# A fused state-space block with gated feed-forward: rows normalised from x by scale and bias, mixes from scaled copies, and each engine's tasks as one cycle

**Profile.** How to read it: one execution, slowest core, us unless ns; L and a number is a source line. 1 busy time by engine, 2 the same in 40 slices (tenths; PEclk the granted TensorE clock), 3 DMA queues, 4 the chain that set the end, 5 groups by cost and what they waited for, 6 DMA issues and landing times.

```text
span 376.5 us, 12510 instructions
## 1 busy us (share of the span) xinstructions
PE 319.4 (85%) x4356; PEld 234.2 (62%) x4356; DVE 327.9 (87%) x816; ACT 283.4 (75%) x657; POOL 226.2 (60%) x302
## 2 busy tenths in 40 slices
PE   0969698999898998899998989899998989898544
PEld 0746475757575766757685757667576757567343
DVE  2443989999999999999999999999999999897961
ACT  2566979888887979789788979798888889775400
POOL 4154765758586775757585866757575867644401
PEclk9987999999999999999999999999999999998965
DMA  7550000100000000000000000000000000001010
GB/s 218 168 173 25 0 4 2 30 1 27 7 2 28 0 28 0 28 2 28 0 0 28 0 28 0 28 0 28 0 28 0 0 28 0 28 1 31 2 30 28
DMA packets 17782, 9.95 MB, mean 26 GB/s; under 512 B 736, under 2 KB 17504, under 8 KB 17760
## 3 DMA queue, kind: packets, MB, share of 16 engines
q1 hardware_dynamic: 17760, 9.66, 8.6%
HBM read 5.46 MB, written 4.19 MB: 26 GB/s over the span
## 4 chain that ended last, share of the span: by engine, by line
PE 59%; issue 14%; ACT 11%; DVE 10%; POOL 3%; DMA 1%; SPq 1%; DVEq 1%; POOLq 0%; ACTq 0%
PE y_ps L288 8%; PE misc L336 8%; PE front L326 5%; PE bcast L258 5%; ACT L629 5%; DVE bcast L781 4%; PE front L436 4%; PE front L275 4%; PE front L344 4%; PE misc L315 3%; PE front L268 3%; PE front L428 3%; DVE masks L789 3%; PE front L303 2%; PE front L296 2%
## 5 line engine op out<-in xcount | busy, mean ns | idle before, releaser
L781 DVE TENSOR_TENSOR_SCAN bcast<-bcast,starts 128x384 f32<-128x384 f32 x128 | 118.9, 952 | 2.9 <-PE bcast L258 2.7
L789 DVE TENSOR_TENSOR masks<-bcast,g_all 128x384 f32<-128x384 f32 x128 | 67.1, 545 | 0.1
L664 POOL TENSOR_TENSOR xc<-x_all,mean 128x512 f32<-128x512 f32 x16 | 16.6, 1040 | 63.0 <-DVE q_all L770 63.0
L258 PE MATMUL bcast<-decay_rows,sel 128*128 128x384 bf16 x128 | 39.6, 330 | 11.3 <-DVE masks L789 8.9
L326 PE MATMUL front<-u_t,w_in 128*128 128x256 f32 x128 | 35.2, 402 | 12.2 <-ACT xn_t L529 12.2
L713 POOL TENSOR_TENSOR dtx<-xs,dt 128x256 f32<-128x256 f32 x64 | 37.4, 617 | 5.2 <-DVE dt L807 5.2
L288 PE MATMUL y_ps<-masks,dtx 64*32 64x128 f32 (+1 forms) x2048 | 34.7, 255 | 3.8 <-DVE masks L789 3.8
L670 POOL TENSOR_TENSOR rstd<-variances,minus_half 128x8 f32<-128x8 f32 x16 | 34.4, 2149 | 5.1 <-DVE variances L777 5.0
L258 PEld LDWEIGHTS bcast<-decay_rows,sel 128*128 128x128 bf16 x128 | 13.5, 106 | 38.4 <-DVE masks L789 23.8
L326 PEld LDWEIGHTS front<-u_t,w_in 128*128 128x128 f32 x128 | 22.9, 199 | 19.9 <-ACT xn_t L529 17.8
L261 PE MATMUL front<-u_t,w_in 128*128 128x512 f32 x64 | 34.6, 626 | 0.0
(11 more groups left out here) (132 smaller groups left out, 872.1 us busy)
## 6 DMA issues: line engine op xcount, KB each, us to landing
x_all<-x SPq DMA_DIRECT2D x16, 256.0 KB, 2.7
out<-x_all SPq DMA_DIRECT2D x16, 256.0 KB, 2.2
wraw<-weights SPq DMA_DIRECT2D x1, 644.0 KB, 4.0
sel<-selectors SPq DMA_DIRECT2D x1, 320.0 KB, 4.8
triangles<-bf_consts SPq DMA_DIRECT2D x1, 128.0 KB, 4.1
rowc<-rows SPq DMA_DIRECT2D x1, 76.0 KB, 3.8
eye<-identity SPq DMA_DIRECT2D x1, 64.0 KB, 2.2
colc<-cols SPq DMA_DIRECT2D x1, 6.5 KB, 3.3
```

Of the source, the lines that this page charges most:

```text
L258: mm(bcast[h % 2][:, 0:WIDE], sel_head[:, h, :], decay_rows[p][:, :], start=True, stop=True).then_inc(bcast_ps, 1)
L781: v.tensor_tensor_scan(bcast[h % 2][:, 0:WIDE], bcast[h % 2][:, 0:WIDE], starts[:, :, :].rearrange("p q i -> p (q i)"), 0.0, ALU.mult, ALU ...
L789: v.tensor_tensor(masks[:, h, :].rearrange("p (q i) -> p q i", q=SEQS), bcast[h % 2][:, 0:WIDE].rearrange("p (q i) -> p q i", q=SEQS), g_a ...
```

**Old kernel.**

| | before |
|---|---|
| median of 3 runs | 379.57 us (378.89 to 380.4) |
| profiled execution, its own time | 378.4 us |
| span of that profile | 376.5 us |
| TensorE / VectorE / ScalarE / GpSimd busy | 319.4 / 327.9 / 283.4 / 226.2 us |
| mean granted TensorE clock (share of full) | 0.965 |

**Task.**

```python
def _mamba2(u, W_in, b_in, A_log, D_skip, dt_bias, W_out, b_out):
    zxbcdt = u @ W_in + b_in
    ...
    dt = jax.nn.softplus(zxbcdt[..., 2 * INNER + 2 * STATE:] + dt_bias)
    decay = jnp.exp(dt * -jnp.exp(A_log))
    dtx = dt[..., None] * xs
    def step(h, inp):
        dec_t, dtx_t, B_t, C_t = inp
        h = dec_t[:, :, None, None] * h + dtx_t[..., None] * B_t[:, None, None, :]
        y = jnp.einsum('bhpn,bn->bhp', h, C_t)
        return (h, y)
    ...
    y = y + D_skip[None, None, :, None] * xs
    return (y.reshape(B, L, INNER) * jax.nn.silu(z)) @ W_out + b_out
def _reference_tuple_inner(x, W_r, W_k, W_v, mu_r, mu_k):
    x_prev = jnp.concatenate([jnp.zeros((B, 1, C), x.dtype), x[:, :-1, :]], axis=1)
    xr = mu_r * x + (1.0 - mu_r) * x_prev
    xk = mu_k * x + (1.0 - mu_k) * x_prev
    r = jax.nn.sigmoid(jnp.einsum('btc,dc->btd', xr, W_r))
    k_act = jnp.square(jax.nn.relu(jnp.einsum('btc,dc->btd', xk, W_k)))
    out = r * jnp.einsum('btc,dc->btd', k_act, W_v)
...
xn = _layernorm(x, axis=-1)
s = xn + _mamba2(_layer_norm(xn, gamma, beta), W_in, b_in, A_log, D_skip, dt_bias, W_out, b_out)
g = _silu(feed_forward(xn, W_r, W_k, W_v, mu_r, mu_k))
x = x + s * g
```

**Patch.** The centred copy xc is gone: GpSimd makes the small shift = rstd * (-mean), and ScalarE makes each normalised tile from x with a scale and a bias. The difference is gone too: ScalarE makes ak and ar, xn_t times mu, and VectorE adds xn_t of the token before, times 1 - mu. The constants count on two semaphores, the triangles and selectors on the later one. Several tasks are split in halves (mask products, output, carry, v, r, dt, normalisations, dtx), and all steps are written out: `before` up to the cut, ten times `step`, then `after_loop`. Each engine's `step` starts elsewhere in the cycle. The orders of the four engines' `step` are below, one task a word; an apostrophe marks a task of step s+1, the others belong to step s. On TensorE bN spreads head N, mA and mB apply the first and second four masks, off is the carry, p the prefixes; on VectorE sN and mN are scan and mask of head N, n the row statistics, L the log1p steps, P the parts of dt*A, soff y_off, ysum_o the sum y_sum, xk and xr the mixes.

```diff
@@ -89,12 +89,14 @@
         variances = sb("variances", [P, 2, TILES])
         minus_half = sb("minus_half", [P, 2, TILES])
         rstd = sb("rstd", [P, 2, TILES])
-        xc = sb("xc", [P, TILES, D])
+        shift = sb("shift", [P, 2, TILES])
         xn = pair("xn", [P, TILES, D])
         uh = sb("uh", [P, TILES, D])
         xn_t = sb("xn_t", [P, SEQS, SEQ + 1])
         u_t = pair("u_t", [P, TOK])
-        diff = sb("diff", [P, SEQS, SEQ])
+        ak = sb("ak", [P, SEQS, SEQ])
+        ar = sb("ar", [P, SEQS, SEQ])
+        mu_rest = sb("mu_rest", [P, 2])
         xr_t = sb("xr_t", [P, SEQS, SEQ])
         xk_t = sb("xk_t", [P, SEQS, SEQ])
         k_relu = sb("k_relu", [P, TOK])
...
@@ -196,15 +198,16 @@
             if not isinstance(value, int) or value > 0:
                 eng.wait_ge(semaphore, value)
 
-        def steps(eng, body):
-
-            for s in range(3):
+        def stages(s):
+
+            return s + 1 < GROUPS, s < GROUPS, 1 <= s <= GROUPS, s >= 2
+
+        def steps(eng, before, body, after_loop):
+
+            before()
+            for s in range(3, 13):
                 body(s, s % 2)
-            with eng.Fori(1, (GROUPS - 2) // 2) as k:
-                body(k * 2 + 1, 1, True)
-                body(k * 2 + 2, 0, True)
-            for s in range(GROUPS - 1, GROUPS + 2):
-                body(s, s % 2)
+            after_loop()
 
         def by_seq(t):
...
@@ -214,12 +217,12 @@
         @block.sync
         def _(sp):
             sp.dma_start(x_all[:, 0:TILES, :], x_tiles[:, 0:TILES, :]).then_inc(x_in[0], 16)
-            sp.dma_start(eye[:, :], identity).then_inc(consts_in, 16)
             sp.dma_start(colc[:, :], cols).then_inc(consts_in, 16)
             sp.dma_start(wraw[:, :], weights).then_inc(consts_in, 16)
+            sp.dma_start(eye[:, :], identity).then_inc(consts_in, 16)
             sp.dma_start(rowc[:, :], rows).then_inc(consts_in, 16)
-            sp.dma_start(triangles[:, :], bf16_consts).then_inc(consts_in, 16)
-            sp.dma_start(sel[:, :], selectors).then_inc(consts_in, 16)
+            sp.dma_start(triangles[:, :], bf16_consts).then_inc(late_in, 16)
+            sp.dma_start(sel[:, :], selectors).then_inc(late_in, 16)
             sp.dma_start(x_all[:, TILES:2 * TILES, :], x_tiles[:, TILES:2 * TILES, :]).then_inc(x_in[1], 16)
             with sp.Fori(1, GROUPS // 2) as k:
                 for i in range(2):
...
@@ -238,7 +241,7 @@
             mm = nc.tensor.matmul
 
 
-            pe.wait_ge(consts_in, 96)
+            pe.wait_ge(consts_in, 64)
             beta = colc[:, C_BETA:C_BETA + 1]
             for n, at in ((0, W_Z), (1, W_Z + P), (4, W_XD), (5, W_XD + P)):
                 mm(misc[:, n:n + 1], wraw[:, at:at + P], beta, start=True, stop=True)
...
-            def apply_masks(p, c):
-
-                for q in range(SEQS):
-                    for a, n in ((0, P), (1, C)):
-                        at, to = q * SPAN + a * P, c * 2 * P + q * P + a * C
-                        for h in range(4 * c, 4 * c + 4):
-                            lane = 32 * (h % 4)
-                            for r in range(2):
-                                rows = slice(r * C, (r + 1) * C)
-                                last = mm(y_ps[r][lane:lane + 32, to:to + n], dtx[p][rows, 2 * q + a, h * HEAD_DIM:(h + 1) * HEAD_DIM],
-                                          masks[rows, h, at:at + n], start=False, stop=True, skip_group_check=True)
-                last.then_inc(y_done, 1)
+
+            def apply_masks(p, c, q):
+
+                for a, n in ((0, P), (1, C)):
+                    at, to = q * SPAN + a * P, c * 2 * P + q * P + a * C
+                    for h in range(4 * c, 4 * c + 4):
+                        lane = 32 * (h % 4)
+                        for r in range(2):
+                            rows = slice(r * C, (r + 1) * C)
+                            last = mm(y_ps[r][lane:lane + 32, to:to + n], dtx[p][rows, 2 * q + a, h * HEAD_DIM:(h + 1) * HEAD_DIM],
+                                      masks[rows, h, at:at + n], start=False, stop=True, skip_group_check=True)
+                if q == SEQS - 1:
+                    last.then_inc(y_done, 1)
...
-            def normalise_u(g):
-                act.wait_ge(xc_ready, g + 1)
-                act.wait_ge(rstd_ready, g + 1)
+            def normalise_u(g, part):
+                act.wait_ge(setup_act, 1)
+                act.wait_ge(shift_ready, g + 1)
                 after(act, ut_ps, g)
-                for t in range(TILES):
-                    fn(uh[:, t, :], xc[:, t, :], ACT.Copy, scale=rstd[:, 1, t:t + 1]).then_inc(uh_ready, 1)
-
-            def normalise_x(g, p):
-                act.wait_ge(xc_ready, g + 1)
-                act.wait_ge(rstd_ready, g + 1)
+                for t in range(2 * part, 2 * part + 2):
+                    fn(uh[:, t, :], x_all[:, bass.ds(g * TILES + t, 1), :].rearrange("p o d -> p (o d)"), ACT.Identity, scale=rstd[:, 1, t:t + 1],
+                       bias=shift[:, 1, t:t + 1]).then_inc(uh_ready, 1)
+
+            def normalise_x(g, p, part):
+                act.wait_ge(setup_act, 1)
+                act.wait_ge(shift_ready, g + 1)
                 after(act, gated_xn_ready, g - 1)
-                for t in range(TILES):
-                    fn(xn[p][:, t, :], xc[:, t, :], ACT.Copy, scale=rstd[:, 0, t:t + 1]).then_inc(xn_ready, 1)
+                for t in range(2 * part, 2 * part + 2):
+                    fn(xn[p][:, t, :], x_all[:, bass.ds(g * TILES + t, 1), :].rearrange("p o d -> p (o d)"), ACT.Identity, scale=rstd[:, 0, t:t + 1],
+                       bias=shift[:, 0, t:t + 1]).then_inc(xn_ready, 1)
...
+            def shares(g, dst, mu, ready, used):
+                after(act, used, g)
+                fn(dst[:, :, :], xn_t[:, :, 1:SEQ + 1], ACT.Copy, scale=colc[:, mu:mu + 1]).then_inc(ready, 1)
...
-            def center(g):
-                at = bass.ds(g * TILES, TILES)
-                pool.wait_ge(norm_chain, g * 9 + 9)
-                after(pool, uh_ready, g * 4)
-                after(pool, xn_ready, g * 4)
-                tt(xc[:, :, :], x_all[:, at, :], mean[:, :].unsqueeze(2).to_broadcast([P, TILES, D]), ALU.subtract).then_inc(xc_ready, 1)
-
             def inverse_deviations(g):
                 pool.wait_ge(var_ready, g * 2 + 2)
                 after(pool, uh_ready, g * 4)
                 after(pool, xn_ready, g * 4)
                 tt(rstd[:, :, :], variances[:, :, :], minus_half[:, :, :], ALU.pow).then_inc(rstd_ready, 1)
-
-            def difference(g):
-                pool.wait_ge(xnt_ready, g + 1)
-                after(pool, xk_ready, g)
-                after(pool, xr_ready, g)
-                tt(diff[:, :, :], xn_t[:, :, 1:SEQ + 1], xn_t[:, :, 0:SEQ], ALU.subtract).then_inc(diff_ready, 1)
-
-            center(0)
+                pool.wait_ge(rstd_ready, g + 1)
+                tt(shift[:, :, :], rstd[:, :, :], mean[:, :].unsqueeze(1).to_broadcast([P, 2, TILES]), ALU.mult).then_inc(shift_ready, 1)
+
+            pool.wait_ge(norm_chain, 9)
             inverse_deviations(0)
 
-            pool.wait_ge(consts_in, 96)
...
 
-            def mix(g, mu, dst, done, used):
-                dve.wait_ge(diff_ready, g + 1)
+            def mix(g, n, part, ready, dst, done, used):
+                dve.wait_ge(ready, g + 1)
                 after(dve, used, g)
-                v.scalar_tensor_tensor(out=dst[:, :, :], in0=diff[:, :, :], scalar=colc[:, mu:mu + 1], in1=xn_t[:, :, 0:SEQ],
+                v.scalar_tensor_tensor(out=dst[:, :, :], in0=xn_t[:, :, 0:SEQ], scalar=mu_rest[:, n:n + 1], in1=part[:, :, :],
                                        op0=ALU.mult, op1=ALU.add).then_inc(done, 1)
...
+            v.tensor_scalar(mu_rest[:, :], colc[:, C_MUR:C_MUR + 2], -1.0, 1.0, ALU.mult, ALU.add)
```

More of the change, by code:

```diff
@@ L310, in prefixes, with carry @@
                 last.then_inc(p_ps, 1)
[L312 to L317, removed]
+            def carry(p, c):
+                for q in range(SEQS):
+                    last = mm(misc[:, (c * SEQS + q) * P:(c * SEQS + q + 1) * P], dtx_r[p][:, q, c * P:(c + 1) * P],
+                              g_all[p][:, q, SPAN:SPAN + P], start=True, stop=True)
+                if c == HALVES - 1:
+                    last.then_inc(off_ps, 1)
             transpose_u(0)
@@ L328, in project_z, with output @@
                 last.then_inc(z_ps, 1)
[L330 to L333 removed]
+            def output(o, p, part):
+                if part == 0:
+                    output_bias()
+                for t in range(2 * part, 2 * part + 2):
                     for c in range(HALVES):
@@ L499, in _, with do_off1, do_rows, do_xs0 @@
-            steps(pe, step)
+            def do_off1(s, p):
+                pb = 1 - p
+                carry(pb, 1)
+            def do_rows(s, p):
+                n, f, b, o = stages(s)
+                g = s
+                pe.wait_ge(setup_dve, 2)
+                pe.wait_ge(parts_ready, g + 1)
```

(353 more changed lines are left out.)

1386 lines of the change are left out of this document (1038 added, 348 removed).

**Predicted.** The prediction took VectorE to bound the steady part. From 379.6 us it took 4 for idle time and 2.5 for the start, and added 1 for the tail: about 374 us, 8 times in 10 between 364 and 384.

**Effect.** New time over old: 1.0222, so slower.

The changed kernel takes 388.22 us, median of 4 runs (385.64 to 389.0), beside 379.78 us for the kernel before on the same chip: the ratio is 1.0222, with a 95% interval of 1.0186 to 1.0258. It is slower, by 8.4 us.

What follows compares the result with a forecast made beforehand.

Steps and rivals of the forecast that it cites:

- the two scaled copies: ScalarE, each step: two added copies, priced by the squared k_act at 0.62 us each.
- VectorE bounds the steady part: Steady part: VectorE, busy 22.32 of 23 us, sets the step; its work hardly changes, only idle time can go.
- The predicted gain: Steady steps: y_sum's 14.5 us wait on VectorE vanishes, part returns elsewhere; at most 8 us won, half taken.
- the 4 us that were to be won: Steady steps: half of the at most 8 us of VectorE idle time, 0.6 us times some 13 steps.
- ScalarE rises to 19.1 us a step, still under VectorE, but close: Steady step: ScalarE's work goes from 17.9 to 19.1 us with two scaled copies, still under VectorE.
- The start gains 2 to 3 us, the tail loses 1: Start: no centred copy or wait for selectors, 2 to 3 us less; tail: later mask products, 1 us more.
- the added block of mask products: Tail: both mask product halves follow the last mask, one more block of about 1 us; counted as 1 us lost.
- The strongest way to the other side: Steady steps: one new TensorE or ScalarE stall holds VectorE 1.2 us a step; steps 21.4 us, about 385 us total.
- Slower, by whatever way: Whole kernel: the outcome of a slower kernel, given a chance of 0.23.

Runs made afterwards that it cites:

- The old order with the new data: Kernel before, with its orders, loop and constants, given only normalisation from x, shift on GpSimd and both scaled copies on ScalarE: 387.0 us, ratio 1.0186.

**Why the prediction was wrong.**

**The main cause is the bias operand of the normalising activations.** Taking a tile from x with a scale and a bias, rather than from the centred copy with a scale, made it 484 ns long instead of 390, eight times a step. Six of the eight stood on a ring, a chain of waits from TensorE to ScalarE and back to TensorE that sets the length of a step. With the bias left out, and nothing else moved, the kernel took 377.84 us instead of 388.22, and the regular step 20.88 us instead of 21.43; the kernel before has 20.86. The prediction had no term for this at all: of ScalarE's new work it counted the two scaled copies, and the new activations as the old ones. That is the step that failed.

The run that left out the bias also changed the function (Identity to Copy). That the operand is the cause rests on pairs of rows of the changed kernel's own trace, all 128x512. From PSUM, Copy and Tanh without a per-partition column take 597 and 589 ns, Identity and Silu with a bias column 691 and 677; from SBUF, k_act (Square) without a column takes 619 ns, and ak and ar (Copy) with one scale column 717 and 725. The Trainium skill, "ScalarE: Activation LUTs", section "What ACT_TABLE_LOAD costs", says that each per-partition pointer operand adds about 93 ns to an activation; the trace agrees, with 88 to 106 ns in these pairs and 90 and 91 ns between the tiles with and without the bias.

**"VectorE bounds the steady part."** This was read from its busy time before, 22.32 of 23 us. But the chain of waits before lay on TensorE for 59% of the span and on VectorE for 10%, so even there other engines stood on the path that sets the step. The predicted gain came about on VectorE itself: the wait of the sum y_sum for the mask products fell from 14.5 us to 0.0, and VectorE's work in three steps fell from 60.5 to 57.1 us. But a step can't be shorter than its ring. VectorE now waits 29.5 us for ScalarE's dt_exp and 21.1 us for TensorE's spread decay rows, and the 4 us that were to be won became 8.0 us lost, 0.57 us in each of fourteen steps.

**"ScalarE rises to 19.1 us a step, still under VectorE, but close."** The size was nearly right, 19.3 us, in part by luck: the copies were taken at 0.62 us and measured 0.72, the eight longer tiles (0.75 us a step) were not counted, and other work of ScalarE must have come out about 0.5 us shorter (17.6 us a step before, 1.44 for the copies and 0.75 for the tiles make 19.8). But busy time was the wrong thing to compare. With the difference made by GpSimd again and both scaled copies gone, ScalarE's work fell to 18.3 us a step, the step stayed at 21.4 to 21.6 and the kernel took 386.45 us, while 0.7 us less in the normalising tiles took 0.55 us off the step. Whether an operation stood on the ring decided, not how much work its engine had.

**"The start gains 2 to 3 us, the tail loses 1."** Both had the wrong sign. The constants that the first work waits for landed at 7.1 us instead of 8.5, and the first projection of xs began 1.4 us earlier (11.75 after 13.18). But the first mask came 2.5 us later (39.14 after 36.67). Without the bias it came at 37.64, so 1.5 us of that went with the bias; the rest is not explained. The tail, from the first mask of group 14, got 5.2 us shorter. That gain belongs to the new order: in all five runs with it the tail took 41.5 to 42.5 us, in the three with the old order 46.6 to 47.7, whatever the data. What the added block of mask products costs there was not measured apart.

**The strongest way to the other side** in the prediction was one new stall of TensorE or ScalarE that holds VectorE for 1.2 us a step, with steps of 21.4 us and 385 us in all. The step came out so, and the time is near; but the cause was not one stall: it was six tiles on a ring, each 94 ns longer. Slower, by whatever way, had been given 0.23.

**The written-out steps** were in the change and not in the prediction. In the changed kernel TensorE stood still for 2.21 us at 230.94 us with nothing to wait for that the profile shows. The DMA records have an instruction block of 16 KB that is loaded from 230.8 us on, for 0.93 us, and a store of the output whose packets run from 230.1 to 232.8 us; TensorE went on at 233.15. From 234.6 to 238.0 us its granted clock was at half (1.2 GHz). The timeline of TensorE there:

```profile
229.79 1.14 PE L295 MATMUL y_ps<-masks,dtx 64*32 64x64 f32 x73
233.15 0.34 PE L261 MATMUL bcast<-decay_rows,sel 128*128 128x384 bf16 x1 [2.21 <-issue]
```

The page counts the loads of that queue, the first row of the changed kernel, which has written-out steps:

```profile
q8 instruction: 35, 0.57, 0.7%
```

and the second of the same kernel with the ten steps as a loop:

```profile
q8 instruction: 17, 0.28, 0.3%
```

With the loop the kernel took 385.99 us, about 2 us less by the ratios, though their intervals overlap, and the stall in mid-run was gone; at the loop's entry one of 1.28 us stayed. The other three kernels with written-out steps have two such stalls each: 1.2 to 1.4 us at 120 to 122 us, where the loop has its own, and 1.0 to 1.3 us at 226 to 231 us, where the changed kernel has its own. Each of these eight stalls stands where a load and a store of the output overlap, and TensorE goes on 0.2 to 0.3 us after the last packet of the store. Loads without a store beside them had no such stall, and some with one (in the changed kernel at 208.7 us) had none either; no run moved the store, so its part is not shown. The Trainium skill, "Runtime: NRT & Kernel Launch", section "Instruction fetch mechanics", calls the crossing of a 16 KB block mostly hidden and prefers written-out code; the first agrees with one long stall at 35 loads, while the second is not borne out here, where the loop was at least as fast.

**What stays open.** The new order with the centred copy and the difference also had a step of 21.43 us (384.89 us in all), but there an operation of VectorE was held up by GpSimd's centred copy (958 ns instead of 161), and ScalarE waited 11.6 us for GpSimd's rstd, so what the order is worth with the old data isn't settled. The old order with the new data took 387.0 us, and 381.63 without the bias: which of the scaled copies and the shift makes up the remaining 0.27 us a step was not tried.

**What to carry to other kernels.**

When several engines are busy for about 90% of a step, look for the ring in the chain of waits: find one operation whose start recurs once a step, and sum what lies between; only what stands on it changes the step. Do this before the change too: an engine that is busy for 97% of the time need not be the one that sets the step. Before folding a subtraction into an activation, price the extra per-partition operand by a pair of rows of the trace that differ in it: at 128 columns it made the operation a quarter longer. And an edit that frees an engine off the ring (GpSimd fell from 14.0 to 11.6 us of work a step) buys nothing when it puts work on an engine on it.

**What the runs showed that was not expected.**

Small operations of VectorE were held up by GpSimd. In the kernel before, one of the eight later log1p steps (128x32) of each group in the loop took 750 to 790 ns and the others 170 to 190: at 140.53 us one ran until 141.29, while GpSimd's yz, begun at 139.97, ran until 141.24. The product dt*A took 396 ns there and ended with GpSimd's gated_xn (at 129.12 and 129.07 us). In the changed kernel they took 192 ns in the mean and 183. Between 60 and 340 us the eight profiles hold 266 such small operations (128x32 or 128x4) of 290 ns or more; every one overlapped an operation of GpSimd and ended 0.02 to 0.05 us after it. The kernel before has 55 of them, the changed one 24. So VectorE's work became about 1.1 us a step smaller because the new order lets fewer of its small operations fall beside one of GpSimd's. An operation on GpSimd can cost time on VectorE too.

The clock of TensorE fell to half for 3.4 us five times in the steady part of the changed kernel (at 135.6, 200.5, 234.6, 268.8 and 333.6 us), and never there in the kernel before or without the bias. It cost little: the two steps around the fall at 135.6 us sum to 43.08 us, against 42.86 for two regular ones, so 0.2 us.
